# Biases by ScalarE and on the residual instead of by matmul; the second layer's film scale summed off TensorE

**Trace summary.** How to read it: one execution, slowest core, us unless ns; L and a number is a source line. 1 busy time by engine, 2 the same in 40 slices (tenths; PEclk the granted TensorE clock), 3 DMA queues, 4 the chain that set the end, 5 groups by cost and what they waited for, 6 DMA issues and landing times.

```text
span 140.0 us, 2378 instructions; the slowest of 8 cores (138.8 to 140.0 us)
## 1 busy us (share of the span) xinstructions
PE 131.5 (94%) x882; PEld 108.3 (77%) x882; DVE 97.9 (70%) x206; ACT 75.4 (54%) x152; POOL 67.7 (48%) x86
## 2 busy tenths in 40 slices
PE   6959999999999979989999999999999999799992
PEld 7955877866888759876687888768788899686791
DVE  0439884647969996899879855479249967999431
ACT  4146389935458174486566679608360232954910
POOL 7438479939419999511555323920077001014530
PEclk9996899999999999999999999999999999999999
DMA  3987999989873956287950000008000000000322
GB/s 71 206 277 208 310 352 333 313 221 298 217 277 97 293 214 198 102 211 198 296 198 0 0 0 0 0 10 289 6 5 2 0 0 0 0 0 5 130 86 84
DMA packets 10539, 19.27 MB, mean 138 GB/s; under 512 B 1048, under 2 KB 1432, under 8 KB 10528
## 3 DMA queue, kind: packets, MB, share of 16 engines
q1 hardware_dynamic: 10528, 19.13, 45.4%
HBM read 18.08 MB, written 1.05 MB: 137 GB/s over the span
## 4 chain that ended last, share of the span: by engine, by line
PE 73%; DMA 11%; ACT 10%; DVE 1%; issue 1%; SPq 1%; POOL 0%
PE psum_w L383 37%; PE psum_k L383 15%; PE psum_t L390 7%; DMA raw_weights<-in_L_cond_film_out_W 6%; DMA x_rows<-in_x 5%; PE psum_k L510 4%; PE psum_t L522 3%; PE psum_k L497 2%; ACT turned L1007 2%; ACT qT L1000 2%; PE psum_w L368 2%; ACT L1021 2%; PE psum_k L450 1%; ACT q L996 1%; ACT turned L967 1%
## 5 line engine op out<-in xcount | busy, mean ns | idle before, releaser
L967 ACT ACTIVATE turned<-psum_t,params 128x128 f32<-128x128 f32 x32 | 12.0, 458 | 9.4 <-PE psum_t L390 7.2
L1103 POOL TENSOR_TENSOR y_rstd<-y_var,minus_half 128x1 f32<-128x1 f32 x8 | 4.5, 566 | 25.6 <-DVE y_var L840 25.6
L1007 ACT ACTIVATE turned<-psum_t,film_shift,film_scale 128x128 f32<-128x128 f32 x32 | 12.1, 460 | 7.3 <-PE psum_t L390 7.3
L1118 POOL TENSOR_TENSOR w_low_o<-raw_weights,w_high_o 128x512 fp32r<-128x512 f32 x8 | 10.4, 1319 | 10.6 <-ACT w_high_o L955 10.6
L776 DVE SCALAR_TENSOR_TENSOR film_shift_rows<-raw_weights,emb_cols,film_shift_rows 128x512 f32<-128x512 f32 x14 | 13.9, 992 | 0.5
L1118 POOL TENSOR_TENSOR w_low_q<-raw_weights,w_high_q 128x512 fp32r<-128x512 f32 x8 | 10.7, 1359 | 7.3 <-ACT w_high_q L955 5.0
L980 ACT ACTIVATE v<-psum_w,v_mask 128x512 f32<-128x512 f32 x8 | 5.5, 689 | 14.9 <-PE psum_w L383 14.9
L1118 POOL TENSOR_TENSOR w_low_k<-raw_weights,w_high_k 128x512 fp32r<-128x512 f32 x7 | 9.4, 1361 | 6.1 <-ACT w_high_k L955 5.4
L383 PE MATMUL psum_k<-w_high_k,turned_high 128*128 128x512 f32 x32 | 10.5, 422 | 1.6 <-DVE turned_high L630 1.5
L996 ACT ACTIVATE q<-q 128x512 f32<-128x512 f32 x8 | 5.1, 632 | 11.5 <-DVE q L731 11.5
L1118 POOL TENSOR_TENSOR w_low_v<-raw_weights,w_high_v 128x512 fp32r<-128x512 f32 x8 | 11.1, 1407 | 0.4 <-ACT w_high_v L955 0.3
(11 more groups left out here) (135 smaller groups left out, 327.2 us busy)
## 6 DMA issues: line engine op xcount, KB each, us to landing
raw_weights<-in_L_cond_film_emb_W SPq DMA_DIRECT2D x4, 1024.0 KB, 15.9
raw_weights<-in_L_cond_W_emb SPq DMA_DIRECT2D x4, 1024.0 KB, 10.0
raw_weights<-in_L_cond_Wv SPq DMA_DIRECT2D x2, 1024.0 KB, 9.0
raw_weights<-in_L_cond_Wq SPq DMA_DIRECT2D x2, 1024.0 KB, 12.3
x_rows<-in_x SPq DMA_DIRECT2D x4, 256.0 KB, 7.4
raw_weights<-in_L_cond_Wk SPq DMA_DIRECT2D x4, 256.0 KB, 7.6
raw_weights<-in_L_cond_Wk SPq DMA_DIRECT2D x1, 1024.0 KB, 8.5
raw_weights<-in_L_cond_film_out_W SPq DMA_DIRECT2D x1, 1024.0 KB, 8.3
```

What stands on the lines that cost most here:

```text
L967: act.activation(turned[:, t, c, :], first_xT(c) if first else psum_t[:, t % 2, c, :], ACT.Identity, scale=params[:, layer, LN_SCALE + c:L ...
L1007: act.activation(turned[:, t, c, :], psum_t[:, t % 2, c, :], ACT.Silu, scale=film_scale[:, layer, c:c + 1], bias=film_shift[:, layer, c:c ...
L1118: pool.tensor_tensor(w_low[m][:, c, :], slot[:, c, :], w_high[m][:, c, :], ALU.subtract)\
```

**Old kernel.**

- time, median of 2 runs: 142.78 us (142.49 to 143.07)
- profiled execution: time, span: 141.77 us, 140.0 us
- cores' spans: 138.8 to 140.0 us
- granted TensorE clock, mean by core: 0.988 to 1.0
- busy: TensorE, VectorE, ScalarE, GpSimd: 94%, 70%, 54%, 48%
- chain that ended last: TensorE, DMA, ScalarE, VectorE: 73%, 11%, 10%, 1%
- DMA traffic: 19.27 MB

**Reference program.**

```python
def layer(x, emb, mask, ...):
    xn = layernorm(x)
    q = xn @ Wq + bq;  k = xn @ Wk + bk;  v = xn @ Wv + bv     # 512x512 each, mask on k and v
    q = softmax(q, over the columns of a head);  k = softmax(k, over the rows)
    att = einsum('bhse,bhsd->bhed', k, v)
    y = einsum('bhtd,bhed->bhte', q, att)
    scale, shift = split(silu(emb) @ film_emb_W + film_emb_b)  # 1024 -> 2 x 512
    h = layernorm(y) * (1 + scale) + shift
    return x + silu(h) @ film_out_W + film_out_b
```

**Modification.** The q bias is copied into the PSUM bank by ScalarE, and the matmuls of q add to it. The output bias is added to the residual rows by VectorE. Both come as rows already repeated over 128 partitions, 512 KB for each layer. In layer 1 ScalarE multiplies the film scale's weights by the embedding, chunk by chunk, and GpSimd sums the eight products; TensorE only turns the sum. Several steps change their place in the lists of TensorE and VectorE.

```diff
@@ constants, buffers
-BIASED = [(Q, 0), (Q, 1), (O, 0), (O, 1)]
+BIASED = [(Q, 0), (O, 0), (Q, 1), (O, 1)]
+EARLY, MIDDLE, LATE = 2, CHUNKS, 2 * CHUNKS
-        bias_rows = sb("bias_rows", [P, DIM])
-        bias_split = sb("bias_split", [P, DIM], F32R)
-        bias_selector = sb("bias_selector", [P, len(BIASED), P], F32R)
+        bias_spread = sb("bias_spread", [P, len(BIASED), DIM])
-        film_shift_psum = w_bank(O, 0).rearrange("p (c n) -> p c n", c=CHUNKS)
+        film_shift_psum = psum_t[:, 1, :, :]
@@ sync: loads of the biases, each behind the weights named
-            def load_biases():
-                ...
-                for row in (0, BIAS_LOW_ROW):
-                    sp.dma_start(bias_rows[row:row + len(BIASED), :], a["biases"]).then_inc(bias_rows_loaded, 16)
+            def load_biases(layer):
+                n = LAYERS * layer
+                sp.dma_start(bias_spread[:, n:n + 2, :].rearrange("p n d -> p (n d)"),
+                             a["biases"][:, n * DIM:(n + 2) * DIM]).then_inc(bias_loaded[layer], 16)
+                if RAW_ORDER[n] == ("film", 0, 3):
+                    load_biases(0)
+                if RAW_ORDER[n] == ("weights", 1, V):
+                    load_biases(1)
@@ tensor: product, project_q, project_out
-                        if bias_first and n == 0 and c == 0:
-                            pe.matmul(bank[:, columns], bias_selector[:, BIASED.index((m, layer)), :],
-                                      alternating(bias_split[:, :])[:, columns.start // 2:columns.stop // 2, :],
-                                      start=True, stop=False)
-                            if m == O and t:
-                                pe.wait_ge(g_high_ready, (TILES - 1) * layer + t)
-                                       start=(not bias_first and c == 0 and n == 0),
-                                       stop=(c == CHUNKS - 1 and n == 2))
+                                       start=(m != Q and c == 0 and n == 0),
+                                       stop=(c == CHUNKS - 1 and n == 2), skip_group_check=(m == Q))
             def project_q(layer, t, between=None):
-                w_bank_free(layer, Q, t)
+                pe.wait_ge(q_seeded, nth(layer, t))
             def turn_film(layer):
-                pe.wait_ge(film_copied, layer + 1)
+                if layer:
+                    pe.wait_ge(film_scaled, EMB_CHUNKS - 1)
+                    pe.wait_ge(xT_scaled, CHUNKS * nth(layer, TILES - 2))
+                else:
+                    pe.wait_ge(film_copied, 1)
@@ tensor: order of the work
-                    film_part(layer, 0)
-                    turn_k_max(layer)
-                project_v(layer, 1)
-                shift_k(layer)
                 if layer == 0:
+                    project_v(layer, 1)
+                    shift_k(layer)
                     film_part(layer, 1)
-                project_v(layer, 2)
+                    project_v(layer, 2)
+                else:
+                    project_v(layer, 1, {MIDDLE: lambda: turn_k_max(layer)})
+                    project_v(layer, 2, {EARLY: lambda: shift_k(layer)})
                 project_v(layer, 3)
-                if layer:
-                    film_part(layer, 1)
...
-                project_q(layer, 3)
+                project_q(layer, 3, {LATE: lambda: (turn_film_shift(layer), turn_q(layer, 2))})
                 attend(layer, 1)
-                turn_q(layer, 2)
-                turn_film_shift(layer)
                 attend(layer, 2)
+                turn_y(layer, 0)
                 turn_q(layer, 3)
-                turn_y(layer, 0)
                 attend(layer, 3)
-                project_out(layer, 0, {MIDDLE: lambda: turn_y(layer, 1)})
+                project_out(layer, 0, {EARLY: lambda: turn_y(layer, 1)})
@@ vector: make_film is split; its five small steps but one move into add_film, ahead of take_q(1)
             def add_film(layer):
-                groups = film_scale_psum.rearrange("p c (a b) -> p c b a", a=CHUNKS)[:, :, 0, :]
+                groups = film_scale_psum if layer else film_scale_psum.rearrange(
+                    "p c (a b) -> p c b a", a=CHUNKS)[:, :, 0, :]
...
+            def bias_residual(layer, t):
+                if t == 0:
+                    dve.wait_ge(bias_loaded[layer], 16)
+                dve.tensor_tensor(x_rows[:, t, :], x_rows[:, t, :], bias_spread[:, BIASED.index((O, layer)), :],
+                                  ALU.add).then_inc(res_biased, 1)
             def add_out(layer, t):
+                dve.wait_ge(res_biased, nth(layer, t))
@@ vector: order (second layer)
                     low_of_x(layer, 2)
+                    for t in range(TILES):
+                        bias_residual(layer, t)
                     raise_k_max(layer, 1)
@@ vector: order (both)
                 weight_film(layer, range(EMB_CHUNKS - 2))
-                copy_film(layer)
+                if layer == 0:
+                    copy_film(layer)
+                    for t in range(TILES):
+                        bias_residual(layer, t)
                 sum_attention(layer)
...
+                add_film_shift(layer)
                 take_q(layer, 3)
                 normalise_y(layer, 0)
-                make_film(layer)
                 divide_y(layer, 1)
                 y_moments_of(layer, 1)
+                divide_y(layer, 2)
+                normalise_y(layer, 1)
                 high_of_first_gated(layer)
-                normalise_y(layer, 1)
                 low_of_first_gated(layer)
-                divide_y(layer, 2)
@@ scalar
+            def seed_q(layer, t):
+                if t < 2:
+                    act.wait_ge(v_ready, nth(layer, t + 2))
+                else:
+                    act.wait_ge(q_shifted, nth(layer, t - 2))
+                if t == 0:
+                    act.wait_ge(bias_loaded[layer], 16)
+                act.copy(w_bank(Q, t), bias_spread[:, BIASED.index((Q, layer)), :]).then_inc(q_seeded, 1)
+            def multiply_film():
+                for c in range(EMB_CHUNKS):
+                    slot, loaded, count = raw_slot("film", 1, c // CHUNKS)
+                    if c % CHUNKS == 0:
+                        act.wait_ge(loaded, count)
+                    act.activation(slot[:, c % CHUNKS, :], slot[:, c % CHUNKS, :], ACT.Copy,
+                                   scale=emb_cols[:, c, 0:1]).then_inc(film_products, 1)
@@ scalar: order
                 mask_v(layer, 0)
-                if layer == 0:
-                    high_of_biases()
+                if layer:
+                    multiply_film()
                 mask_v(layer, 1)
                 for t in range(TILES):
                     exp_k(layer, t)
                 mask_v(layer, 2)
+                seed_q(layer, 0)
                 mask_v(layer, 3)
+                seed_q(layer, 1)
...
                     exp_q(layer, 0)
+                    seed_q(layer, 2)
                 exp_q(layer, 1)
                 copy_q(layer, 0)
+                seed_q(layer, 3)
@@ gpsimd (the splitting of the biases and their selector go)
+            def sum_film():
+                pool.wait_ge(film_turned, 1)
+                for c in range(1, EMB_CHUNKS):
+                    slot, _, _ = raw_slot("film", 1, c // CHUNKS)
+                    so_far = film_scale_rows[:, :]
+                    if c == 1:
+                        so_far = slot[:, 0, :]
+                    pool.wait_ge(film_products, c + 1)
+                    if c > 1:
+                        pool.wait_ge(film_scaled, c - 1)
+                    pool.tensor_tensor(film_scale_rows[:, :], so_far, slot[:, c % CHUNKS, :], ALU.add)\
+                        .then_inc(film_scaled, 1)
                     low_weights(layer, Q)
+                    sum_film()
@@ host: layout of the biases
+    biases = [np.broadcast_to(inputs.pop(BIAS_NAMES_OF[layer][m]).reshape(1, DIM), (P, DIM)) for m, layer in BIASED]
```

More of the change, by code:

```diff
@@ L193, in build_program @@
         params_loaded, emb_loaded, masks_loaded = sem("params_loaded"), sem("emb_loaded"), sem("masks_loaded")
-        bias_rows_zero, bias_rows_loaded, bias_v_loaded = (
-            sem("bias_rows_zero"), sem("bias_rows_loaded"), sem("bias_v_loaded"))
+        bias_v_loaded = sem("bias_v_loaded")
+        bias_loaded = [sem(f"bias_loaded_{layer}") for layer in range(LAYERS)]
+        q_seeded, res_biased = sem("q_seeded"), sem("res_biased")
         ident_pairs_ready = sem("ident_pairs_ready")
-        bias_split_step, bias_selector_ready, bias_ones_ready = (
-            sem("bias_split_step"), sem("bias_selector_ready"), sem("bias_ones_ready"))
+        bias_ones_ready = sem("bias_ones_ready")
         stored = sem("stored")
@@ L205, in build_program @@
         (emb_cols_zero, emb_cols_ready, film_used, film_weighted, film_copied, film_turned, film_summed, film_added,
-         film_step) = (
+         film_step, film_products, film_scaled) = (
```

(38 more changed lines are left out.)

14 lines of the change are left out of this document (1 added, 13 removed).

**Forecast.** TensorE was taken to bound nearly all of the kernel. The first layer gave nothing in sum, the second 2.2 us, plus 0.4 us for waits perhaps counted twice: 142.8 - 2.6 = 140.2 us, range 137.8 to 142.4.

**After the run.** Run time went up by 3.0%.

The changed kernel takes 148.99 us (median of 12 runs, 146.55 to 152.27) against 143.33 us before (10 runs): ratio 1.030, 95% interval 1.021 to 1.038. It is slower. Ratios compare fast executions alone, of which the changed kernel had three (146.55, 147.64 and 148.70 us), so 1.030 is less than the quotient of the two medians, 1.039. The profiled execution took 149.1 us; several of its cores show a lowered TensorE clock for a few microseconds each, while the medians of its two dies are alike (143.5 us).

The account below looks back on a forecast made before the run.

Parts of the forecast that it names:

- the first layer at nothing in sum: First layer: weight loads and residual additions cost about 1.3 us; q(3) bias and output stage give back about 1.3 us.
- the second at 2.2 us less: Second layer: 1.1 us kept up to attend(3) and 1.1 us more from the output stage.
- 0.4 us of gain for which no row stood: Whole kernel: 0.4 us added to the gain for waits that may have been counted twice.
- TensorE bounds nearly all, so 5.5 us of its work count: Both layers: sixteen bias matmuls, 3.5 us, and the second layer's two film parts, 2.0 us, leave TensorE; not all expected.
- What takes its place mostly fits: Second layer: ScalarE's multiplies, 4.4 us, fit 5.19 us idle; GpSimd's sums, 9.5 us, end near 101; residual additions hidden.
- VectorE has about 1.3 us more of film steps ahead of q(1): Second layer: attention starts 2 us earlier, but VectorE then sets the pace, with about 1.3 us more film steps before q(1).
- The second layer gains 1.1 us up to attend(3): Second layer up to attend(3): 1.1 us of gain kept, because VectorE sets the pace after attention starts 2 us earlier.
- The bias loads and the residual additions cost 1.3 us in the first layer: First layer after attention: one more MB before or beside output weights, 2.7 us of additions before VectorE's attention sum; about 1.3 us.
- The output stage gives 1.1 us in each layer: Second layer: 1.1 us from earlier turn of y(1) and no biases; first: about 1.3 us together with the q(3) bias.
- The way to slower that I named: First layer's output weights 3.4 us late, q's seeds behind them, VectorE eating the second layer's gain: 145.8 us; over 2% slower 0.04.

**Why the prediction was wrong.**

I forecast 140.2 us, a gain, and the median became 148.99 us; the ratio is 1.030 (1.021 to 1.038), slower. The main cause of the outcome is a meeting of two engines: four small steps of the first layer's film were moved on VectorE into a stretch where GpSimd subtracts weights all the time. Together they took 3.0 to 4.8 us on the eight cores instead of 0.64. The kernel before with nothing but this move took 148.56 us against 142.73, ratio 1.045 (1.037 to 1.052), at least as much as the whole change. A second cause in the same stretch is the biases with their loads: the kernel before with only the biases changed took 146.90 us, ratio 1.032 (1.021 to 1.043). The two overlap, so the losses don't add.

By stages, I had put the first layer at nothing in sum and the second at 2.2 us less, and added 0.4 us of gain for which no row stood. By the medians of the cores the first layer became 4.4 us longer and the second 0.7.

- **TensorE bounds nearly all, so 5.5 us of its work count.** This step failed first. TensorE was busy 94% of the span, but VectorE, ScalarE and GpSimd stood right behind it. In the kernel before with only the biases changed, four output biases of 0.22 us (0.9 us) were gone from TensorE in each layer, and the output stages took 15.47 us as before in the first layer and 14.85 for 14.94 in the second; the wait for ScalarE's rounding grew from 0.30 to 0.62 us instead. In the changed kernel the 2.0 us of film work gone from the second layer left its stretch from the first k matmul to the end of attention at 27.90 us, from 27.66.
- **What takes its place mostly fits.** ScalarE's multiplies did: 5.00 us in an idle stretch of 5.2. GpSimd's sums ended in time for their reader at 108.6 us, which is all I asked of them. I didn't ask what VectorE does beside them: its small step behind k's maximum took 1.25 us for 0.16 and the diagonals 1.70 for 0.69, and TensorE waited 1.90 us. With the film put back on TensorE both were at 0.16 and 0.69 again, and the second layer up to its attend(0) was 0.6 us shorter.
- **VectorE has about 1.3 us more of film steps ahead of q(1).** The mechanism was named, and the price was right in the second layer, where GpSimd was by then idle (a reduction of 0.68 us and four steps of 0.16). In the first layer the four steps cost 3.0 to 4.8 us, and I had given them nothing there. Durations were taken from a quiet stretch and used in a crowded one.
- **The second layer gains 1.1 us up to attend(3).** It lost 1.55 us there instead. Of this 0.5 us come with the biases: in the kernel before with only the biases changed, ScalarE's copies of q's bias put off GpSimd's subtractions by 0.65 us, VectorE's first long step behind attention took 1.50 us for 0.84 beside them, and the stretch from attention to attend(0) took 9.93 us for 9.39. Another 0.6 us come with GpSimd's sums of the film, and the last 0.4 with the new order, most of it ahead of attend(3).
- **The bias loads and the residual additions cost 1.3 us in the first layer.** The direction was right, the size near: with the biases alone the stretch from attention to attend(0) grew by 1.6 us. The additions took 2.5 us but ended about when attention did. What counts is the arrival of the weights. The rounding of the output weights started 7.3 us after attention before, and 9.3 with the biases alone. The rounding of the next layer's k weights, which stands ahead of q(0)'s exponential, started 0.6 us ahead of the end of attention before, and 0.05 to 2.1 us behind it with the biases alone; there TensorE waited 0.9 to 1.7 us for q(0) on four cores. With the small steps and the second half of the bias loads both moved behind, and the film back on TensorE, the output weights were at 7.7 us, and the stretch to attend(0) was back at 9.89 us from 12.56 (9.85 before). What the seeds of q (ScalarE's copies of the bias into PSUM) cost by themselves in the first layer was not separated from the loads.
- **The clock was missing from the sum.** Ahead of the first layer's attend(0) TensorE waited at most 0.8 us before; after, 1.6 to 3.7. Behind such waits the granted clock was at its lower level, 1.2 GHz, on five of eight cores, and the stretch from attend(0) to attend(3) took 10.9 us in the median and 12.06 at worst. With idle matmuls in the wait it took 9.14 us in the median and 9.24 at most. In the second layer the wait of 1.9 us beside GpSimd's sums cost none of the changed kernel's cores the clock in its profile, but with the small steps moved to a later place it cost three of eight, 1.7 us each. The metric is the slowest core, so the worst one pays for all. Filling did not shorten the whole (1.038): on half of the cores the idle matmuls delayed the work behind them, and on two the clock had fallen earlier. The Trainium skill, "TensorE: Matmul & The Clock Gate", section "What's actually happening", says that a gate passes full or half clock by how busy the engine has lately been; the granted clock of 0.55 to 0.59 behind the 3.72 us wait agrees.
- **The output stage gives 1.1 us in each layer.** Right in direction: 0.6 and 0.9 us. But with the biases alone it was 0 and 0.1, so it comes from the new order, the earlier turn of y(1), and hardly from the biases. And the order takes most of it ahead of the output stage: from the second layer's attend(0) to its attend(3) the biases alone brought 8.84 to 8.62 us, and with the new order it is 9.23, with a wait of 1.10 us ahead of attend(3). Both stretches together are 23.78 us before, 23.47 with the biases alone and 23.32 after.
- **The way to slower that I named** (late output weights, 145.8 us) was one of the two limits, and I gave all of "slower" 4%. The other limit, VectorE beside GpSimd, was visible in the trace of before: in the stretch where the steps went, its film sums took 1.41 and 1.69 us, while the same instruction took 0.74 in the second layer's q stretch:

```profile
47.02 1.41 DVE L776 SCALAR_TENSOR_TENSOR film_shift_rows<-raw_weights,emb_cols,film_shift_rows 128x512 f32<-128x512 f32 x1
...
109.46 0.74 DVE L776 SCALAR_TENSOR_TENSOR film_shift_rows<-raw_weights,emb_cols,film_shift_rows 128x512 f32<-128x512 f32 x1
```

Moving only the small steps of the changed kernel to a later place brought little (1.027, 1.020 to 1.034): GpSimd was busy there too, the late weights then set attend(0), and the slowest core lost 1.7 us of clock in the second layer. With the later steps, the later loading of the second layer's biases and the film back on TensorE together the ratio was 1.022 (1.017 to 1.026). What is left then is the biases, the new order with its waits of 2.3 and 1.1 us ahead of attend(3) and the lower clock behind them, and a longer start of the kernel whose cause is open. The new order was not tried alone, so its share in the first layer is argued, not shown. Open too is why the changed kernel with nothing but the later bias load had a pair of cores with a lowered clock in all five executions (1.062).

**What to carry to other kernels.**

A busy share of 94% doesn't say that work taken off that engine counts: look at each stage for who stands right behind it, and whether the work removed was only filling a wait. Before an instruction moves to another place, look up what the engines that share something with it do at the new place, and take its duration from a row measured in such company. A cause that disappears alone may bring nothing when a second limit lies a microsecond behind; test it from the other side as well, by putting it alone into the kernel before.

**What the hardware showed.**

- Four VectorE instructions on 128x4 numbers cost 0.16 us each in quiet. One after another beside GpSimd's 128x512 subtractions (1.25 to 1.35 us each) they took up to 1.31 us each and 3.0 to 4.8 us together: each ended about when one of the subtractions did. A reduction from PSUM just ahead of them kept 0.16 us.
- The same VectorE step of 128x256 numbers took 0.84 us or 1.50 us by where GpSimd's subtractions, each 1.3 us, stood when it began, and a shift of 0.65 us of ScalarE's work was enough to move them.
- TensorE's clock fell behind waits of very different length: on one core of the kernel with the biases alone behind waits of 1.10 and 1.85 us, while a core of the changed kernel waited 2.58 us and kept it.

```profile
48.76 0.66 PE L383 MATMUL psum_t<-ident,q 128*128 128x128 f32 x4 [1.10 <-ACT q L1005]
...
53.95 1.33 PE L502 MATMUL psum_k<-att,qT 128*128 128x132 f32 x8 [1.85 <-ACT qT L1009]
55.07 1.06 PE L383 MATMUL psum_t<-ident,q 128*128 128x128 f32 x4
```

```profile
52.73 1.17 PE L502 MATMUL psum_k<-att,qT 128*128 128x132 f32 x8 [2.58 <-ACT qT L1010]
53.73 0.60 PE L383 MATMUL psum_t<-ident,q 128*128 128x128 f32 x4
```

The first fence is the slowest core of the kernel with the biases alone: the transposes behind attend(0) take 1.06 us. The second is core 0 of the changed kernel, where they take 0.60.
